# Products with C in a state-space scan: which engine multiplies, and a shorter softplus and norm

**Profile.** One profiled execution on the slowest core, in us unless ns is written; L12 is line 12 of the kernel. 1 busy time (PEld: TensorE's weight loads), 2 busy tenths in 40 slices (PEclk: granted clock), 3 DMA queues, 4 the chain that ended last, 5 costly groups with the idle time before them and its releaser, 6 DMA issues.

```text
span 2497.8 us, 23899 instructions; the slowest of 8 cores (2491.3 to 2497.8 us)
## 1 busy us (share of the span) xinstructions
PE 1813.9 (73%) x6962; PEld 819.0 (33%) x6962; DVE 2264.6 (91%) x2298; ACT 1399.1 (56%) x2307; POOL 2112.0 (85%) x684
## 2 busy tenths in 40 slices
PE   1676677666677666676766677766488998788888
PEld 0222222222222222222222222222144554787577
DVE  3499999999999999999999999999969999899578
ACT  0566666766666666667666667666422221543522
POOL 1499999999999999999999999999948998665056
PEclk9788888888888888888888888888689999899789
DMA  5566666566666566666566666566410000000101
GB/s 158 93 106 119 104 117 111 93 102 121 104 112 117 93 99 121 107 111 117 95 97 119 109 108 121 96 97 115 74 48 1 0 1 0 1 1 1 35 22 47
DMA packets 123251, 205.75 MB, mean 82 GB/s; under 512 B 23792, under 2 KB 28912, under 8 KB 121968
## 3 DMA queue, kind: packets, MB, share of 16 engines
q1 hardware_dynamic: 120288, 202.72, 47.5%
q10 hardware_dynamic: 2832, 1.49, 0.3%
HBM read 13.29 MB, written 4.19 MB: 7 GB/s over the span
## 4 chain that ended last, share of the span: by engine, by line
POOL 37%; issue 16%; PE 15%; DVE 15%; DMA 7%; ACT 6%; SPq 3%; ACTq 1%; POOLq 0%; DVEq 0%
POOL arena L1006 18%; PE bank L425 15%; POOL arena L1016 7%; DMA arena<-arena 6%; POOL over L1025 5%; DVE v_part L1307 3%; SPq L366 3%; POOL arena L997 3%; DVE arena L1178 3%; POOL over L1028 3%; DVE arena L1170 2%; ACT bank L733 2%; POOL over L1031 1%; DVE arena L1317 1%; ACT L738 1%
## 5 line engine op out<-in xcount | busy, mean ns | idle before, releaser
L1170 DVE TENSOR_TENSOR_SCAN arena<-bank,state,arena 128x512 f32<-128x512 f32 x1024 | 1225.8, 1263 | 57.8 <-issue 46.2
L1006 POOL TENSOR_TENSOR arena<-arena 128x2048 f32<-128x2048 f32 x256 | 1154.1, 4542 | 10.2 <-DMA arena<-arena 10.2
L733 ACT ACTIVATE bank<-arena,a_neg 128x512 f32<-128x512 f32 x1024 | 702.6, 690 | 542.1 <-DVE arena L1170 536.9
L425 PE MATMUL bank<-arena,w_c 128*128 128x512 f32 x704 | 405.3, 712 | 157.4 <-DVE arena L1186 155.5
L425 PE MATMUL bank<-arena,sum_sel 128*32 128x512 f32 x2048 | 315.1, 704 | 252.0 <-DVE arena L1178 248.9
L1016 POOL TENSOR_TENSOR arena<-arena 128x2048 f32<-128x2048 f32 x96 | 434.0, 4521 | 65.8 <-ACT state L722 65.8
L1178 DVE TENSOR_TENSOR arena<-arena,bank 128x2048 f32<-128x2048 f32 x160 | 362.8, 2268 | 15.7 <-PE bank L425 15.5
L425 PEld LDWEIGHTS bank<-arena,w_c 128*128 128x128 f32 x704 | 159.0, 232 | 362.7 <-DVE arena L1186 187.5
L425 PE MATMUL bank<-v_part,w_hl 128*128 128x256 f32 x1728 | 229.1, 293 | 36.3 <-DVE v_part L1307 33.8
L425 PEld LDWEIGHTS bank<-v_part,w_hl 128*128 128x128 f32 x1728 | 219.5, 199 | 52.1 <-DVE v_part L1307 41.8
L425 PE MATMUL bank<-arena,c_sel 128*128 128x512 f32 x320 | 188.7, 675 | 20.6 <-DVE arena L1178 20.6
(11 more groups left out here) (148 smaller groups left out, 2368.8 us busy)
## 6 DMA issues: line engine op xcount, KB each, us to landing
arena<-arena SPq DMA_DIRECT2D x512, 256.0 KB, 4.6
arena<-arena SPq DMA_DIRECT2D x768, 64.0 KB, 3.9
xres<-in_x SPq DMA_DIRECT2D x8, 1024.0 KB, 11.6
out<-arena SPq DMA_DIRECT2D x16, 256.0 KB, 2.0
arena<-over SPq DMA_DIRECT2D x32, 64.0 KB
arena<-in_w SPq DMA_DIRECT2D x2, 576.0 KB, 5.7
arena<-in_t_rot SPq DMA_DIRECT2D x1, 1024.0 KB, 7.4
arena<-in_conv_rows ACTq DMA_DIRECT2D x1, 512.0 KB
```

The costliest lines, as they stand in the source:

```text
L425: return pe.matmul(dst, lhs, rhs, start=start, stop=stop)
L733: act.activation(da_ps[i % DA_BANKS][:, :], delta_rep[h][:, d, :], ACT.Exp, scale=a_neg[:, QUADS * k + d:QUADS * k + d + 1]).then_inc(S["d ...
L1006: pool.tensor_tensor(chain[q % X_BUFS], du_rep[h], b_sb[g].unsqueeze(1).broadcast_to([C, QUADS, T]), ALU.mult).then_inc(S["drive_ready"], 1)
L1170: dve.tensor_tensor_scan(x, da_ps[i % DA_BANKS][:, :], x, state[:, QUADS * k + d:QUADS * k + d + 1], ALU.mult, ALU.add).then_inc(S["scan_r ...
```

**Timings so far.**

| what | value |
|---|---|
| time, median of 3 runs | 2500.69 us (2499.51 to 2547.6) |
| the profiled execution | 2499.57 us, span 2497.8 us |
| VectorE busy | 2264.6 us (91%) |
| GpSimd busy | 2112.0 us (85%) |
| TensorE busy | 1813.9 us (73%) |
| ScalarE busy | 1399.1 us (56%) |

**Task.**

```python
xn = (xf - mu) * rsqrt(var + 1e-05) * ln_w + ln_b       # xf: group norm of x, by position
xin, z = split(xn @ W_in.T)
u = silu(causal_conv(xin, conv_w) + conv_b)
dt, Bm, Cm = split(u @ W_xproj.T)
delta = softplus(dt @ W_dt.T + b_dt)
A = -exp(A_log)
def step(h, xs):
    dA = exp(d_t[..., None] * A)
    h = dA * h + (d_t * u_t)[..., None] * B_t[:, None, :]
    y = einsum('bdn,bn->bd', h, C_t)                     # the products with C, and their sum
    return h, y
y = (ys + u * D) * silu(z)
x = x + y @ W_out.T
# then three layers of convolutions, each behind a group norm (not touched)
```

**Patch.** Of a tile's eight products with C, units 2 and 5 are now GpSimd's, units 3 and 6 ScalarE's, and units 0, 1, 4 and 7 VectorE's. For a ScalarE unit TensorE transposes 128 positions of the four pieces into the bank `c_ps`, which brings positions to the partitions; there C of one state is a column, and ScalarE multiplies by it as it copies back into the unit's buffer, in four instructions of 128 x 128; TensorE then sums the states by matrix products that transpose back. This is done in four blocks for each unit. `turn_rates` makes the columns of C once a tile. Softplus is `max(z, min(log(1 + exp(z)), 20))` with the bias of `dt` inside the matrix product, where it was `relu(z) + log(1 + exp(-|z|))`. The group norm's scale is multiplied once into the matrix that takes the mean away, and its shift becomes a bias, so the tile that ScalarE normalised before is no longer made.

```diff
+TURNED, BLOCKS = (6, 3), T // C
+TURN_AT = {3: {(0, 0): 0, (0, 1): 1, (0, 3): 2, (1, 1): 3}, 6: {(0, 1): 0, (0, 3): 1, (1, 0): 2, (1, 1): 3}}
...
-    "b0": -4, "b1": -3, "b2": -2, "b3": -2, "c1": -2, "c3": 1,
-    "skip0": -1, "skip1": 3, "gate0": 6, "gate1": 10, "project": 12, "stats": 15,
+    "b0": -4, "b1": -3, "b2": -2, "b3": -2, "c1": 3, "c2": 0,
+    "turn": -2, "skip0": -1, "skip1": 3, "gate0": 6, "gate1": 10, "project": 12, "stats": 15,
 }
...
-    return q % UNITS in (1, 3, 5)
+    return q % UNITS in (2, 5)
+
+
+def on_act(q):
+
+    return q % UNITS in TURNED
+
+
+def turned(q):
+
+    return sum(on_act(j) for j in range(q))
...
+VECTORED = [sum(not on_pool(j) and not on_act(j) for j in range(n)) for n in range(NUNITS + 1)]
...
+def c_spread(g, n):
+
+    return sum(on_pool(UNITS * t + g) or on_pool(UNITS * t + GROUPS + g) for t in range(n))
...
                 pe.wait_ge(S["dts_ready"], t + 1)
                 if vectored(q):
                     pe.wait_ge(S["prod_ready"], vectored(q))
+                if turned(q):
+                    pe.wait_ge(S["tprod_ready"], BLOCKS * turned(q))
                 mm(c_ps[:, :], c_sel[:, k % GROUPS, :], dts[t % 2]).then_inc(S["cbc_ready"], 1)
...
+            def turn_rates(t):
+                pe.wait_ge(S["dts_ready"], t + 1)
+                pe.wait_ge(S["lnv_ready"], min(t + 2, TILES))
+                if t >= 2:
+                    pe.wait_ge(S["x0_upd"], t - 1)
+                rows = ident[:, C_ROW:C_ROW + DS].rearrange("p (s g) -> p g s", s=STATES)[:, 2:4, :]
+                for b in range(BLOCKS):
+                    m = mm(mid_ps[1][:, 2 * STATES * b:2 * STATES * (b + 1)].rearrange("p (m s) -> p m s", s=STATES),
+                           dts[t % 2][:, C * b:C * (b + 1)], rows)
+                m.then_inc(S["ct_ps"], 1)
+
+
+            def turn_block(q, b):
+                if b == 0:
+                    pe.wait_ge(S["scan_ready"], QUADS * (q + 1))
+                    pe.wait_ge(S["prod_ready"], vectored(q))
+                else:
+                    pe.wait_ge(S["tprod_ready"], BLOCKS * turned(q) + b)
+                for d in range(QUADS):
+                    m = pe.transpose(c_ps[:, C * d:C * (d + 1)], chain[q % X_BUFS][:, d, C * b:C * (b + 1)], ident)
+                m.then_inc(S["ht_ready"], 1)
+
+
+            def turned_sums(q, b):
+                h = q % UNITS // GROUPS
+                pe.wait_ge(S["tprod_ready"], BLOCKS * turned(q) + b + 1)
+                for s in range(STATES):
+                    m = mm(y_ps[h][:, C * b:C * (b + 1)], chain[q % X_BUFS][:, s, C * b:C * (b + 1)], ident,
+                           start=False, stop=(q % UNITS == GROUPS - 1 and b == BLOCKS - 1 and s == STATES - 1))
+                if b == BLOCKS - 1:
+                    m.then_inc(S["sums_done"], 1)
+
...
+                t = tile_at(w, "turn")
+                if t is not None:
+                    turn_rates(t)
                 q = unit(w)
-                if q is not None and not on_pool(q):
+                if q is not None and on_act(q):
+                    turn_block(q, 0)
+                if q is not None and not on_pool(q) and not on_act(q) and q % UNITS not in (4, 7):
                     bcast_c(q)
+                q = unit(w - 1)
+                if q is not None and on_act(q):
+                    if q % UNITS == 6:
+                        turn_block(q, 2)
+                    turn_block(q, 3)
+                q = unit(w - 2)
+                if q is not None and on_act(q):
+                    turned_sums(q, 3)
                 for q in (w - 2, w - 1):
-                    if unit(q) is not None and due(q) == w:
+                    if unit(q) is not None and not on_act(q) and due(q) == w:
                         sums(q)
                 for h in range(HALVES):
                     t = tile_at(w, f"skip{h}")
                     if t is not None:
                         skip(t, h)
+                q = unit(w)
+                if q is not None and on_act(q):
+                    turn_block(q, 1)
+                    if q % UNITS == 3:
+                        turn_block(q, 2)
+                q = unit(w - 1)
+                if q is not None and on_act(q):
+                    for b in range(BLOCKS - 1):
+                        turned_sums(q, b)
...
-                    pe.wait_ge(S["g_ready"], t + 1)
                     if t:
                         pe.wait_ge(S["delta_ready"], t)
-                    mm(mid_ps[0][:, :], center, g_tile).then_inc(S["cen_ready"], 1)
+                    mm(mid_ps[0][:, :], center, px(t)).then_inc(S["cen_ready"], 1)
...
+                q = unit(w)
+                if q is not None and q % UNITS in (4, 7):
+                    bcast_c(q)
...
+            def turned_product(q, b):
+                t, m = q // UNITS, TURNED.index(q % UNITS)
+                act.wait_ge(S["ht_ready"], BLOCKS * turned(q) + b + 1)
+                act.wait_ge(S["ct_ready"], t + 1)
+                h_t = c_ps[:, :].rearrange("p (m s) -> p s m", s=STATES)
+                for s in range(STATES):
+                    a = act.activation(chain[q % X_BUFS][:, s, C * b:C * (b + 1)], h_t[:, s, :], ACT.Copy,
+                                       scale=c_turned[t % 2][:, b, m, s:s + 1])
+                a.then_inc(S["tprod_ready"], 1)
...
-                    act.activation(g_tile, px(t), ACT.Identity, scale=grstd, bias=gshift).then_inc(S["g_ready"], 1)
...
-                    act.activation(sq, mid_ps[0][:, :], ACT.Square).then_inc(S["sq_ready"], 1)
+                    act.activation(sq, mid_ps[0][:, :], ACT.Square, bias=cen_bias).then_inc(S["sq_ready"], 1)
...
+                t = tile_at(w, "turn")
+                if t is not None and n == 0:
+                    act.wait_ge(S["ct_ps"], t + 1)
+                    act.activation(c_turned[t % 2], mid_ps[1][:, 0:2 * BLOCKS * STATES].rearrange("p (b m s) -> p b m s", b=BLOCKS, s=STATES),
+                                   ACT.Copy).then_inc(S["ct_ready"], 1)
+                for later in range(2):
+                    q = unit(w - later)
+                    at = TURN_AT[q % UNITS] if q is not None and on_act(q) else {}
+                    if (later, n) in at:
+                        turned_product(q, at[later, n])
...
-                    act.activation(tmp[:, n, :], mid_ps[n][:, :], ACT.Abs, bias=dt_b[:, n:n + 1]).then_inc(S["abs_done"], 1)
-                    act.wait_ge(S["abs_done"], HALVES * t + n + 1)
-                    act.activation(mid_ps[n][:, :], mid_ps[n][:, :], ACT.Relu,
-                                   bias=dt_b[:, n:n + 1]).then_inc(S["relu_done"], 1)
+                    act.activation(tmp[:, n, :], mid_ps[n][:, :], ACT.Exp).then_inc(S["exp_done"], 1)
                 if t is not None and n == 2:
-                    act.wait_ge(S["abs_done"], HALVES * (t + 1))
-                    act.activation(tmp, tmp, ACT.Exp, scale=-1.0).then_inc(S["exp_done"], 1)
-                if t is not None and n == 3:
-                    act.wait_ge(S["exp_done"], t + 1)
+                    act.wait_ge(S["exp_done"], HALVES * (t + 1))
                     act.activation(tmp, tmp, ACT.Ln, bias=1.0).then_inc(S["sp_ready"], 1)
...
-                    pool.wait_ge(c_in[g], spread_done * (t + 1))
+                    pool.wait_ge(c_in[g], spread_done * c_spread(g, t + 1))
...
+                if layer == 0:
+                    dve.tensor_scalar(center, center, grstd, None, ALU.mult).then_inc(S["center_ready"], 1)
...
-                    dve.tensor_tensor(xn[:, D_CONV - 1:], mid_ps[0][:, :], rs, ALU.mult).then_inc(S["xn_ready"], 1)
+                    if t:
+                        dve.wait_ge(S["hist_done"], t)
+                    else:
+                        dve.wait_ge(S["cenb_ready"], 1)
+                    dve.scalar_tensor_tensor(out=xn[:, D_CONV - 1:], in0=mid_ps[0][:, :], scalar=cen_bias, in1=rs,
+                                             op0=ALU.add, op1=ALU.mult).then_inc(S["xn_ready"], 1)
...
-                    dve.wait_ge(S["relu_done"], HALVES * (t + 1))
                     dve.wait_ge(S["sp_ready"], t + 1)
                     for h in range(HALVES):
                         if t:
                             dve.wait_ge(delta_in[h], rep_done * t)
-                        a = dve.tensor_tensor(delta[:, h, :], mid_ps[h][:, :], tmp[:, h, :], ALU.add)
+                        a = dve.scalar_tensor_tensor(out=delta[:, h, :], in0=tmp[:, h, :], scalar=LINEAR_FROM,
+                                                     in1=mid_ps[h][:, :], op0=ALU.min, op1=ALU.max)
                     a.then_inc(S["delta_ready"], 1)
...
-                if q is not None and held(q) and d == 0:
+                if q is not None and held(q) and not on_pool(q) and d == 0:
                     read_out(q)
                 q = unit(w)
-                if q is not None and not on_pool(q) and not held(q) and d == (2 if q % UNITS == 0 else 3):
```

(65 more changed lines are left out.)

**Predicted.** VectorE and GpSimd were taken to bound the first layer; relieved, a tile falls from 53.4 to 51.1 or perhaps 50.5 us, 73 to 93 us less over 32 tiles. Forecast 2,418 us, range 2,375 to 2,465.

**After the run.** New time over old: 1.182, so slower.

The changed kernel took 2962.05 us (median; 2956.54 to 3021.1) against 2506.88 us for the kernel before on the same chip: a ratio of 1.182, 95% interval 1.177 to 1.187. It is 455 us slower, where 2,418 us had been forecast. The run of 3021.1 us had one die at a lower granted clock (0.82 instead of 0.87); the ratio leaves such runs out.

A forecast was written before the change was run, and what follows sets the result against it.

The forecast's parts named there:

- VectorE and GpSimd limit the first layer: First layer: both engines nearly full, 51.6 and 51.5 us of a 53.4 us tile; the change takes them to 49.3 and 47.
- ScalarE goes to 42 us a tile, TensorE to 45: First layer: 32 copies of 0.3 us raise ScalarE from 36 us; 64 small products, less sums, raise TensorE from 37.
- The eight sums taken away: TensorE: eight sums of 0.7 us and one spread of C, subtracted from about 14 us of new small products.
- Both still fit under 50 us: ScalarE at 42 and TensorE at some 45 us a tile stay under 50, though waiting for each other block by block.
- I allow half a microsecond a tile: Allowance for block-by-block waits over one bank and unit 4's spread of C, coming behind unit 3's last block.
- The strongest way to the other side: TensorE's in-order queue, waiting for ScalarE, delays decays or sums by over 2 us a tile; gain gone, 2,505 us.
- Slower by over 2%: Whole kernel: the outcome slower, given chance 0.07, against 0.75 for faster by over 2% and 0.18 for within 2%.
- 73 to 93 us of gain: Whole kernel: a tile falling from 53.4 to 51.1 or 50.5 us, over 32 tiles.

**Why the prediction was wrong.**

The change gave two of a tile's eight products with C to ScalarE. For each, TensorE transposes four blocks, one at a time, into the bank `c_ps`; ScalarE copies each block back, multiplied by C; TensorE then sums the copies in small products (the turned sums). The same bank holds the spread of C, which TensorE makes for each product of VectorE.

The main cause of the loss is this hand-off of blocks between TensorE and ScalarE, inside TensorE's in-order queue. Between blocks TensorE stands for ScalarE's copies, 9.0 us a tile; everything that it does for the other engines comes late behind that. With the waits of the hand-off taken out and all products and copies kept, in the same order, the time fell from 2962.05 to 2626.74 us (335 of the 455 us lost against the kernel before). With the spread of C moved up ahead of the turned sums as well, it was 2524.55 us. The place of the spread for two of VectorE's products, at the end of TensorE's step, is the second cause: moving it up alone gave 165 us.

Point by point:

- *VectorE and GpSimd limit the first layer, and the change relieves both by 2.27 and 4.5 us a tile.* Right as a reading of the kernel before, and the products taken away lasted 2.27 and 4.52 us. One line was misread: the drive that ends when VectorE's scan starts at 1051.91 us is the first of the two that start at 1047.28 us, not the second, and the trace names nothing that this scan waited for. After the change neither engine limits: they are busy 73% and 70% of the stretch from 600 to 1,600 us.
- *ScalarE goes to 42 us a tile, TensorE to 45.* ScalarE was nearly right, TensorE too small: 606.44 and 724.09 us in 1,000, at 68.3 us a tile, are 41.4 and 49.5 us. A copy of 128 columns took 366 ns (0.3 us was forecast). Of the small products, for which 0.2 to 0.25 us was put without a row, the turned sums took 0.24 us each where nothing slowed them (12 in a row 2.84 us) and the transposes 0.36 us. The eight sums taken away, counted as 0.7 us each or 5.6 us, relieved TensorE by 1.2 us a tile (165.5 to 144.9 us of busy time in 17 tiles): their records overlap, and before the change 1,084 of them with a mean of 698 ns kept it busy only 165.5 us.
- *Both still fit under 50 us, so VectorE keeps the pace.* This is the step that failed. Busy time that fits into a tile does not show that the work fits where an in-order queue stops in the middle of a step. TensorE's 49.5 us are still under 50; its stops for ScalarE, 9.0 us a tile, came on top, and behind them stood some 10 us of products in one run, twice a tile.
- *"I allow half a microsecond a tile" for the spread of C before the product of unit 4.* The right place, priced at a sixteenth: VectorE waited 7.85 us there, and as long again for unit 7, where nothing was allowed, 15.7 us a tile in all. The forecast named only the last transposed block ahead of the spread and not the sums, turned sums, projection and centring that were queued between them.
- *The strongest way to the other side: TensorE's in-order queue, with transposes that wait for ScalarE, holds back the decays or the sums by over 2 us a tile, 2,505 us.* The queue is what happened, but the price was 14.6 us a tile. Decays and sums did come late (VectorE waited 2.8 us a tile for decays, 47.6 us in 17 tiles, and GpSimd 16.3 us for buffers that sums set free); the spread of C, VectorE's longest wait, was not named there. "Slower by over 2%" had a chance of 7%: TensorE waited for ScalarE five times a tile (85 times in 17), and none of these waits was followed through the queue.
- *73 to 93 us of gain.* Even without the hand-off and with the spread moved up nothing of it came: 1.0% slower than before (0.8 to 1.2%). There TensorE ran 18 us without a gap over two convolutions and the turned work; behind that VectorE waited 4.2 us a tile for the spread of unit 0, more than the 2.27 us product it had given away, and GpSimd 7.0 us for buffers, more than its 4.5. Which of the two waits limits that kernel is not shown.

The parts do not simply add up. The spread moved up gave 165 us with the hand-off and 102 us without it (2626.74 to 2524.55), and the hand-off taken out gave 335 and 273 us. The same late place of the spread, put into the kernel before, cost 1.0%: an order is only as dear as the queue ahead of it. And the load counts too: with the spread moved up and the hand-off in place, leaving out three quarters of the turned sums gave 157 us. The shorter softplus and the norm's scale in the matrix, alone, gave a ratio of 0.9985 (0.9946 to 1.0024); they have no part in it.

What stays open: taking out the hand-off also raised TensorE's granted clock in the layer, from 0.85 to 0.91. For the same products TensorE was then busy 45.5 us a tile (728.7 us in 16 tiles) instead of 49.6 (644.5 us in 13), so quicker products give at most some 4 us a tile, 130 of the 335 us, by this estimate; how much they gave no run tells. That kernel took out all waits between the two engines at once, so it does not show which of them costs most, nor what the single bank adds. A hand-off over two banks was not tried: the kernel's eight banks are all in use.

**What to carry to other kernels.**

Before work is moved to an engine with room, write down that engine's queue over a step and mark every wait in it: what stands behind a wait is late by the wait, whoever needs it. A back-and-forth between two in-order engines puts such waits in the middle of both queues, and the room that the busy share shows may not be usable: here taking these waits out was worth 335 us. An instruction that a full engine needs (here a 1 us spread of C) goes ahead of work that nobody is waiting for.

**What the runs showed of the hardware.**

TensorE's granted clock was low through part of the hand-offs, and stayed low for the products behind them. In the kernel after, by stretch:

```profile
core 0: us, PE busy (x) PEld busy (x) DVE busy (x) ACT busy (x) POOL busy (x), PEclk, DMA share, GB/s
1040.00:1045.70 5.70, 2.71 (x15) 2.31 (x15) 5.70 (x6) 4.73 (x12) 5.70 (x2) 0.54 0.39 59
1045.70:1051.60 5.90, 5.90 (x10) 2.38 (x9) 5.53 (x6) 2.46 (x7) 1.75 (x1) 0.58 0.91 208
1051.60:1058.60 7.00, 5.77 (x43) 4.01 (x42) 1.28 (x1) 6.14 (x15) 3.28 (x1) 1.00 0.92 133
1058.70:1062.10 3.40, 3.40 (x10) 1.51 (x9) 0.00 (x0) 0.62 (x1) 1.15 (x1) 1.00 0.62 55
```

In the first stretch TensorE is busy 2.71 of 5.70 us, with transposes and one stop of 2.99 us for ScalarE, and the granted clock is 0.54, close to the lower of its two levels (0.50, 1.2 GHz). The hand-off alone is not what lowered it: the clock fell at about 1040.5 us, before that stop, behind 6.5 us in which TensorE had been busy 3.33 us and had stood for VectorE (1.49 us) and for nothing that the profile shows (1.68 us). The convolution of one half that follows runs at 0.58 and takes 6.07 us; the same eight records of the other half, behind 7 us at 1.00 (2.4 GHz), take 3.60 us. The kernel before had this too, without any hand-off:

```profile
1006.09 6.16 PE L425 MATMUL bank<-arena,w_c 128*128 128x512 f32 x8 [5.71 <-DVE arena L1186]
```

Its granted clock was 0.58 in that convolution, and the layer's mean was 0.86 before the change and 0.85 after it. So in these traces a stop before a block of products cost twice, as itself and as a slow start. In the kernel after, the slow convolution stands between two blocks of unit 6, and ScalarE waits 3.8 us for the second.

A transpose of 128 x 128 in float32 is one record where a product of the same size is two: the 32 transposes of a tile left 544 records in 17 tiles, the 32 turned sums 1,080 (some records are missing). The eight transposes from 1020.1 to 1023.6 us in the kernel after, at a granted clock near 0.50, lasted 418 to 473 ns each; the group's mean is 358 ns, and in the kernel without the hand-off it is 277 ns. The Trainium skill, "TensorE: Matmul & The Clock Gate", section "Part 4: PE-mode transpose", gives about 275 ns in one kernel and 390 ns alone, for bf16; both of these float32 means lie within that range, and the eight at the low clock above it.
